# Scores of head pairs by one full-height matmul against block-diagonal keys

**Trace summary.** The page is one execution under the profiler, slowest core; times in us unless marked ns, Lnnn a source line. Parts: engine busy times, 40 slices in busy tenths (PEclk is TensorE's granted clock), DMA queues, the critical chain, the costliest instruction groups (busy, mean ns, idle before and its releaser), DMA issues.

```text
span 372.1 us, 9450 instructions
## 1 busy us (share of the span) xinstructions
PE 336.7 (90%) x2589; PEld 251.8 (68%) x2589; DVE 311.3 (84%) x1367; ACT 230.9 (62%) x685; POOL 140.4 (38%) x254
## 2 busy tenths in 40 slices
PE   5897999999698999999999999999999999999961
PEld 4834555556467777777877778776777777777851
DVE  2697787887788999899899999999999899999740
ACT  2333321214456787877778787787877778786841
POOL 0020211203641434547264463734447364463222
PEclk9999999999859999999999999999999999999986
DMA  6914000000000000000000000000000000000000
GB/s 175 244 46 116 0 0 0 0 0 3 0 1 2 2 9 3 8 0 7 0 7 7 0 7 0 7 7 0 7 0 7 0 7 7 0 7 0 9 7 7
DMA packets 12657, 6.59 MB, mean 18 GB/s; under 512 B 3508, under 2 KB 12236, under 8 KB 12644
## 3 DMA queue, kind: packets, MB, share of 16 engines
q1 hardware_dynamic: 12644, 6.43, 6.6%
HBM read 5.36 MB, written 1.06 MB: 17 GB/s over the span
## 4 chain that ended last, share of the span: by engine, by line
DVE 40%; PE 38%; issue 14%; ACT 3%; DMA 2%; DVEq 2%; POOL 1%; SPq 1%; POOLq 0%; ACTq 0%
PE bk L432 11%; DVE ssb L1081 8%; PE bq L481 5%; DVE k L1150 4%; PE bk L443 3%; DVE ss L1143 3%; PE bq L363 3%; DVE qh L1181 3%; PE bk L341 3%; DVE pTl L1109 3%; DVE nm L1093 3%; PE bk L344 2%; PE bk L456 2%; DMA rows<-in_p_rows 2%; DVE gs L966 1%
## 5 line engine op out<-in xcount | busy, mean ns | idle before, releaser
L1352 POOL TENSOR_TENSOR biasm<-bias,maskb 128x512 f32<-128x512 f32 x64 | 80.1, 1270 | 7.8 <-DVE mx L1081 7.6
L718 ACT ACTIVATE pr<-ssb,nm 128x128 f32<-128x128 f32 x256 | 81.4, 393 | 0.0
L432 PEld LDWEIGHTS bk<-kT,qT 64*128 64x128 f32 x512 | 63.4, 194 | 19.5 <-DVE mx L1081 9.9
L432 PE MATMUL bk<-kT,qT 64*128 64x128 f32 x512 | 75.5, 292 | 0.5 <-ACT kT L772 0.4
L1081 DVE CUSTOM_DVE_ANT_0 ssb<-bk,biasm 128x128 f32<-128x128 f32 x256 | 59.0, 286 | 9.6 <-issue 6.0
L1109 DVE TENSOR_TENSOR pTl<-bk,pTh 128x512 f16<-128x512 f32 x64 | 43.8, 684 | 0.9 <-ACT pTh L725 0.7
L725 ACT ACTIVATE pTh<-bk 128x512 f16<-128x512 f32 x64 | 38.0, 593 | 8.6 <-PE bk L443 8.6
L443 PE MATMUL bk<-const,pr 128*128 128x128 f32 x256 | 40.3, 280 | 0.3 <-ACT pr L718 0.3
L443 PEld LDWEIGHTS bk<-const,pr 128*128 128x128 f32 x256 | 28.4, 141 | 13.0 <-issue 5.3
L672 ACT ACTIVATE gs<-bk 128x512 f32<-128x512 f32 x20 | 11.9, 595 | 37.6 <-PE bk L341 36.6
L467 PE MATMUL bq<-wq,xnb 128*128 128x512 f32 x64 | 35.2, 636 | 0.0
(11 more groups left out here) (220 smaller groups left out, 703.8 us busy)
## 6 DMA issues: line engine op xcount, KB each, us to landing
xa<-in_x SPq DMA_DIRECT2D x4, 256.0 KB, 4.9
biasr<-relbias_scratch SPq DMA_DIRECT2D x4, 256.0 KB, 4.2
out<-ores SPq DMA_DIRECT2D x16, 64.0 KB, 1.6
wq<-in_L_cond_Wq SPq DMA_DIRECT2D x1, 512.0 KB, 3.9
wo<-in_L_cond_Wout SPq DMA_DIRECT2D x1, 512.0 KB, 4.8
rows<-in_p_rows SPq DMA_DIRECT2D x1, 304.0 KB, 6.5
wg<-in_L_cond_w_gate SPq DMA_DIRECT2D x1, 256.0 KB
wu<-in_L_cond_w_up SPq DMA_DIRECT2D x1, 256.0 KB
```

The costliest lines, as they stand in the source:

```text
L432: last = mm(SB[g % 2][:, i * T:(i + 1) * T], qT[half, HG * (g // 2) + i, :], kT[half, :], start=True, stop=True)
L718: last = fn(pr[:, g % 2, i, :], ssb[:, g % 2, i, :], ACT.Exp, bias=nm[:, HG * g + i:HG * g + i + 1])
L1352: g_.tensor_tensor(biasm[:, hs, :], bias[:, hs, :], maskb[:, bass.ds(m, 1), :].to_broadcast([128, HG, T]), ALU.add).then_inc(g_bias, 1)
```

**Starting point.**

| | before |
|---|---|
| time, median of 3 runs | 374.28 us |
| span of the profiled execution | 372.1 us |
| PE busy | 336.7 us (90%) |
| PE weight load busy | 251.8 us (68%) |
| DVE busy | 311.3 us (84%) |
| ACT busy | 230.9 us (62%) |
| POOL busy | 140.4 us (38%) |
| score matmuls (L432) | 512 instructions, 75.5 us busy, 292 ns mean |
| chain that ended last | DVE 40%, PE 38%, issue 14%, ACT 3% |

**Reference program.**

```python
q = (xn @ Wq).reshape(b, n, 16, 64).transpose(0, 2, 1, 3)
k, v = split(xn @ Wkv)                 # one head of 64 for all 16 query heads
# a null key and a null value (rows of cond_64) are put in front of k and v
q = l2norm(q) * q_scale
k = l2norm(k) * k_scale
sim = einsum('bhid,bjd->bhij', q, k) * 8.0 + attn_bias     # a bias for each head
sim = where(causal or masked, -max, sim)
out = einsum('bhij,bjd->bhid', softmax(sim), v)
x = x + ln(out.transpose(...).reshape(b, n, 1024) @ Wout, g_out)
```

**Patch.** The key's transposed tile gets twice the width. The key stands on partitions 0 to 63 of columns 0 to 127 and on partitions 64 to 127 of columns 128 to 255; the two other blocks are set to zero once. One matmul over all 128 partitions of a query tile then gives the scores of its even head in 128 columns and those of its odd head in the next 128. A group is now two query tiles, and the heads are in their natural order everywhere, so the permuted views go.

```diff
-        kT = sb("kT", [128, T])
+        kT = sb("kT", [128, 2 * T])
...
-                first = (8 * (g // 2) + g % 2) * REL
-                src = bass.AP(tensor=scratch.tensor, offset=first, ap=[[1, 128], [2 * REL, HG], [1, T]])
+                src = bass.AP(tensor=scratch.tensor, offset=HG * g * REL, ap=[[1, 128], [REL, HG], [1, T]])
...
             def scores(m, g):
...
                 if g < 2:
-                    pe.wait_ge(c_kT, m + 1)
+                    pe.wait_ge(c_kT, 2 * m + 2)
...
-                half = slice(D * (g % 2), D * (g % 2) + D)
-                for i in range(HG):
-                    last = mm(SB[g % 2][:, i * T:(i + 1) * T], qT[half, HG * (g // 2) + i, :], kT[half, :],
+                for i in range(HG // 2):
+                    last = mm(SB[g % 2][:, 2 * i * T:2 * (i + 1) * T], qT[:, HG // 2 * g + i, :], kT[:],
                               start=True, stop=True)
...
             def keys_T(m):            # on ACT
...
-                fn(kT[:], MB[:, 0:T], ACT.Copy, scale=ksc8[:, 0:1]).then_inc(c_kT, 1)
+                for r in range(2):
+                    rows_r = slice(D * r, D * r + D)
+                    fn(kT[rows_r, r * T:(r + 1) * T], MB[rows_r, 0:T], ACT.Copy, scale=ksc8[rows_r, 0:1]).then_inc(c_kT, 1)
...
             v.memset(zrow[:], 0.0)
+            v.memset(kT[:], 0.0)
...
             def attention(m, g):      # on DVE
...
-                v.tensor_tensor(head_view(an[:], g), pn[:, HG * g:HG * g + HG], den[:, 1, :], ALU.mult)
-                on_g = on[:].rearrange("p (G i r) d -> p G r i d", G=2, r=2)[:, g // 2, g % 2]
-                v.tensor_tensor(on_g, o_g[:, :, 0:D],
+                v.tensor_tensor(an[:, HG * g:HG * g + HG], pn[:, HG * g:HG * g + HG], den[:, 1, :], ALU.mult)
+                v.tensor_tensor(on[:, HG * g:HG * g + HG], o_g[:, :, 0:D],
...
             def biased_null_logits(m):
...
-                order = "p (G i r) -> p G r i"
-                for G in range(2):
-                    last = v.tensor_tensor(nnl[:, 0, :].rearrange("p (G r i) -> p G r i", G=2, r=2)[:, G],
-                                           nnl[:, 1, :].rearrange(order, G=2, r=2)[:, G],
-                                           nullb.rearrange(order, G=2, r=2)[:, G], ALU.subtract)
-                last.then_inc(e_nl, 1)
+                v.tensor_tensor(nnl[:, 0, :], nnl[:, 1, :], nullb, ALU.subtract).then_inc(e_nl, 1)
```

More of the change, by code:

```diff
@@ L39 @@
 ROWS = 6 * H + 2 * NH + 3 * D
-def head_view(ap, g):
-    v = ap.rearrange("p (G i r) -> p G r i", G=NH // 8, r=2)
-    return v[:, g // 2, g % 2, :]
 def build(nc, a, out):
@@ L510, in null_weights_T @@
                 else:
-                    pe.wait_ge(c_kT, B)
+                    pe.wait_ge(c_kT, 2 * B)
                 tr(MB[0:NH, 256:256 + T], an[:], ident).then_inc(t_anT, 1)
```

**Effect.** Run time went up by 1.0%.

The changed kernel takes 378.46 us (median of 20 runs, 377.45 to 381.04) against 374.98 us for the kernel before in the same runs (373.08 to 377.63): ratio 1.0102, 95% interval 1.0081 to 1.0123. It is slower by 1%. The lowest times of the two kernels lie 4.4 us apart, their medians 3.5.

The account below looks back on a forecast made before the run. A chain of waits, about 11 us on DVE then 5 us on PE, was taken to set the 16.03 us step. -0.24 + 0.2 gave about -0.04 to -0.08 us per step, about -1 us in 16 steps: 373.3 us, range 370.0 to 376.5.

Parts of the forecast that it names:

- Matmuls, 0.24 us per step saved on PE: PE, two of four score groups on the chain: each falls from 1.15 to 1.03 us, giving 0.24 us per step.
- The second key copy, 0.25 us more on ACT: ACT: the key copy becomes two on half the partitions, each as long; the second ends near 229.71 instead of 229.46.
- The first score group 0.2 us later: PE: first score group begins near 229.82 instead of 229.59, waiting for the second key copy; takes back 0.2 us per step.
- This balance: Per step: 0.24 us saved by score matmuls against 0.2 us taken back by the key copy, about -0.04 to -0.08 us.
- The 0.25 us that ACT loses ... fits into the 0.68 us that DVE idles before the sums: ACT and DVE: ACT's lost 0.25 us, with the later low part on DVE, fits into DVE's 0.68 us idle time.
- The way named for a slower time: Later ACT chain delays second query copy and third score group, matmuls hardly gain: 0.25 us per step stay, 378.3 us.
- The other condition of that way: PE: the 8 score matmuls, at 284 ns mean each, hardly gain from being joined.
- The memset in the setup, put at nothing: Setup: a short memset beside the first loads, taken to cost nothing.

**Why the prediction was wrong.**

The forecast was 373.3 us in a range of 370.0 to 376.5; the kernel took 378.46 us beside 374.98 us, 1.0% slower. One step of the attention loop (one item) takes 16.40 us instead of 16.03. The main cause is the second key copy on ACT. Behind it on ACT's list, with one copy of probabilities between them, stands the seed of the previous item's output chain: two operations on one column with which the normalisation of that output begins. The two half-height copies hold this seed up by 0.65 us, and through the chain it holds up two things: a masked bias on POOL, for whose end the small DVE operation `nm` (the negated maxima of a score group) must wait, and the second query copy on ACT, for which the third score group on PE must wait. With the second copy taken out, and with it the odd heads' scores, the kernel took 368.82 us beside 375.02; with two half-height copies put into the old kernel and nothing else changed, 382.15 beside 375.02. With both copies kept and only the seed moved ahead of the copy of probabilities it took 371.96 beside 374.90.

- Matmuls, 0.24 us per step saved on PE: right in kind, too small. The stretch of PE from the start of the first score group to the transposes of the item's last group of probabilities went from 3.14 us to 2.64. A group is 0.12 us shorter (1.15 to 1.03), as forecast, but not by its streaming: once running, its eight old PE instructions start 0.112 us apart and its four new ones 0.216, which is 0.03 us per group. What fell away is the wider spacing where instructions on 64 rows and on 128 rows follow each other, behind the first of a group and in what follows it: behind four transposes the next score group starts 0.44 us after their start instead of 0.58. The whole change without the second copy is worth 6.2 us (375.02 to 368.82).
- The second key copy, 0.25 us more on ACT: mis-sized. The key copies held ACT for 0.77 us instead of 0.25, so 0.52 us more. The estimate took the spacing of full-height operations. The seed behind them came 0.65 us later, because it also started 0.13 us later behind the copy of probabilities. Two full-height copies in the same place, with which the scores become sums over two heads, held ACT for 0.50, and the kernel then took 373.07 us, in the range and beside the forecast.
- The first score group 0.2 us later: it was 0.38 us, and yet the whole stretch from the start of the step (the first unit queries) to the sums on DVE that wait for the attention values became 0.12 us shorter (5.76 to 5.64 us), where 0.04 to 0.08 was forecast. This balance, on which the whole sum rested, was right in sign, and the sum counted nothing else.
- "The 0.25 us that ACT loses ... fits into the 0.68 us that DVE idles before the sums": this is the step that failed. The low part of the probabilities did fit in. But DVE's sums were only one of the things that hang on ACT's list. The seed of the output chain stood behind the delayed copy and had no slack: its input came 2.64 us after the start of the step, and it started at 2.67. What it feeds, POOL's masked bias, was already what `nm` waited for: the operation took 0.48 us where the same one elsewhere took 0.15. That `nm` went to 1.18 us.
- The time left the range through these two errors together, the size of the copy and the branch that was left out; with either one gone it is inside. With the copies' cost near the one forecast it was 373.07 us, and with their full cost but the seed out of their way 371.96 us.
- The way named for a slower time, that the late ACT list holds up the second query copy and the third score group, for 378.3 us, did happen: the third score group waited 0.47 us for that copy. It is one of two branches; the other, the masked bias and `nm`, was the later one by about 0.13 us. Narrowing that masked bias to one column brought the step from 16.40 to 16.27 us. The other condition of that way, that the joined matmuls hardly gain, did not hold, so that its 378.3 us lies beside the measured 378.46 is in part chance. The forecast gave a loss of over 1% a chance of 0.14.
- The memset in the setup, put at nothing: no run shows a cost. The first unit queries came at 97.6 us in the kernel before and at 97.0 to 97.7 in three kernels with the memset (at 99.7 in the profiled execution of the changed kernel, where the granted clock was 0.83 between 20 and 40 us, 1.00 in the kernel before).

**What to carry to other kernels.**

When an engine that works off its list in order gets one more operation, go down the list past the next consumer: every operation behind it moves, and the one to look for is the one whose input arrives just as the engine reaches it, however small it is. A DVE operation of four columns that takes 0.5 or 1.1 us instead of 0.15 is a wait in disguise, and what it waits for may be on the critical path although no semaphore and no idle time shows it. Of three such waits in a step here, the first moved the step by 0.13 us when it was taken away, and the second stands before a longer one. In a loop over several engines there can be two gates 0.1 to 0.2 us apart; taking one away proves it and gains little, and it is the common source of both that has to be moved: that gained 0.57 us per step here.

**What the runs showed of the hardware.**

- ACT operations of full height follow each other with an overlap of about 0.1 us; two copies from partitions 0 to 63 and 64 to 127 did not overlap, and neither did the full-height operation behind them: 0.77 us of ACT for the two, 0.50 us for two copies of twice the height. Half height and start at partition 64 were not tried apart.
- `nm`, 128x4 with both inputs in SBUF, took 0.15 us with POOL's neighbouring operation cut to 0.20 us, and 1.18 us with it at 1.27 us; at 0.35, 0.48, 0.59, 0.93 and 1.18 us it ended within 0.03 us of POOL's operation, and at 0.15 us it ran freely.
- `k`, the key norm, 128x64 with both inputs in SBUF, took 0.21 to 0.22 us for the first two items and 1.00 to 1.02 us for the 14 others, in which it ended 0.08 to 0.09 us behind a masked bias of POOL. That this is the same wait was not tested by a run.
- A score group of 1,024 columns took 1.15 us as eight PE instructions on 64 rows and 1.03 us as four on 128 rows (1.13 where PE had waited for ACT before it). Within a group the starts lie 0.112 us apart in the old form, with 0.21 us behind the first, and 0.216 us in the new one; the transposes behind an old group, on 128 rows, start 0.20, 0.17 and 0.11 us after the one before, behind a new group 0.22 and then 0.11. So the streaming alone is worth 0.03 us per group (8 x 0.112 against 4 x 0.216), and the rest of the saving lies where instructions on 64 rows and on 128 rows meet. No run took this apart.
